# A convolutional linear-attention block: x loaded a second time by group, keys, values and queries projected in fp32 row halves, every engine's order rewritten

### What is the reference?

```python
x = x + block(_gn(x))
# block(x): res = x
xn = group_norm(x, gn1_w, gn1_b, 32)
qkv = einsum('oc,bchw->bohw', qkv_w, xn) + qkv_b      # 3 * 128 rows
q_norm = softmax(q * 16**-0.5, axis=pixels)           # 8 heads of 16
k_norm = softmax(k, axis=the 16 of a head)
context = einsum('bhdn,bhen->bhde', k_norm, v)
out = einsum('bhde,bhdn->bhen', context, q_norm)
out = einsum('oc,bchw->bohw', out_w, out) + out_b
out = group_norm(out, gn2_w, gn2_b, 1)                # over the whole image
return out + res
```

### Which lines change?

Nearly every line is new. In words:

- x comes twice: by channel as before (`x_sb`), and by group (`xg_sb`: a partition holds the two channels of one group of one image, 512 numbers; four images fill the 128 partitions). The loads of the two kinds alternate on SP. Pair 0's group statistics are one `bn_stats` on DVE, those of the others two ACT passes (`group_mean`, `group_squares`). After the power on POOL, one matmul with a 0/1 matrix (`spread_norm`) copies a group's four numbers to its channels, and two DVE operations (`coefficients`) finish them. `group_average`, `group_variance` and the split of x and of the weights are gone, and so are the stacking DMAs.
- The normalised pair (`affine`) is written by DVE for pair 0 and by POOL for the others; `residual` is on POOL too.
- Keys, values and queries of all pairs are fp32 matmuls with one image in each half of PE's rows. Each image's queries have a PSUM bank to themselves; their bias is no matmul but goes into the shift of the exponential (`query_shift`, POOL). Key sums are on DVE for pairs 0, 1 and 7, on POOL for the rest.
- Context and fold work on two halves of 64 columns, so the mask has 128 columns instead of 256. The output's mean comes from the sums of the queries (`means`), its variance from an ACT pass (`squares`); no `bn_stats` of the output.
- One output bank instead of two. The loop is gone: each engine's order is written out for all eight pairs.

The core of the diff, cut:

```diff
-GROUPED = ((0, 1), (1, 3), (3, 5), (5, 8))
+XN = "DPPPPPPP"
+DVE_SUMS = (0, 1, 7)
+            load_groups(0, 0, 1, rows(0))
+            load_channels(0, 0, 1)
+            sp.wait_ge(b_zero, 1)
+            sp.dma_start(brow[0:97:32, :], b_kv).then_inc(b_in, DMA)
+            load_groups(1, 0, 1, rows(1))
...
+            def affine(p):          # pool
+                affine_waits(pool, p)
+                nc.gpsimd.tensor_scalar(xn[:, p % 3, :], x_sb[:, p, :], coef[:, p, SCALE:SCALE + 1],
+                                        coef[:, p, SHIFT:SHIFT + 1], ALU.mult, ALU.add).then_inc(xn_ready["P"], 1)
+            def query_shift(p):
+                pool.wait_ge(qmax_ready, p + 1)
+                nc.gpsimd.tensor_scalar(qshift[:, p % 2, :], nqmax[:, p % 2, :], qb[:], qb[:],
+                                        ALU.subtract, ALU.add).then_inc(qshift_ready, 1)
+            # pool's order, pairs 2 to 6
+            query_shift(2) key_sums(2) affine(4) key_sums(3) query_shift(3) affine(5)
+            output_rstd(0) output_scale(0) output_rstd(1) output_scale(1) residual(4)
+            query_shift(4) key_sums(4) output_rstd(2) output_scale(2) affine(6) affine(7)
+            query_shift(5) key_sums(5) output_rstd(3) output_scale(3) key_sums(6) query_shift(6)
...
+            def squares(p):         # act
+                act.wait_ge(out_done, p + 1)
+                act.wait_ge(cb_ready, p + 1)
+                nc.scalar.activation(sq_junk[:], o_ps[:, 0:PIX], ACT.Square, bias=cb[:, p % 2:p % 2 + 1],
+                                     accum_out=sq[:, p % 2:p % 2 + 1]).then_inc(sq_ready, 1)
...
+            def project(p, first, last):     # pe: fp32, one image in each half of the rows
+                for chunk in range(CHUNKS):
+                    for image in range(2):
+                        nc.tensor.matmul(kv_ps[p % 2][:, image * CHUNKS + chunk, first:last, :, :],
+                                         xn[rows(image), p % 3, chunk * P:(chunk + 1) * P],
+                                         w_kv[rows(image), first * HIDDEN:last * HIDDEN], ...)
+            def queries(p):
+                wait(pe, qexp_ready, p)
+                for image in range(2):
+                    ins = nc.tensor.matmul(q_ps[:, image, 0:PIX], w_q[rows(image), :], xn[rows(image), p % 3, :],
+                                           start=True, stop=True, skip_group_check=True)
+            def context(p):
+                for image in range(2):
+                    for chunk in range(CHUNKS):
+                        blk = image * CHUNKS + chunk
+                        for half in range(2):
+                            cols = slice(half * HALF, (half + 1) * HALF)
+                            ins = nc.tensor.matmul(ctx_ps[cols, image, :], vs[:, p % 2, blk, cols],
+                                                   ek[:, p % 2, blk, cols], ...)
+            # pe's order at the start, and that of a middle pair
+            warm_up(9) spread_norm(0) warm_up(4) output_bias_mean() keys(0) queries(0) warm_up(3)
+            spread_norm(1) values(0) keys_values(1) warm_up(2) spread_norm(2) context(0) queries(1) folds(0) ...
+            outputs(2) keys_values(5) context(3) variance(2) folds(3) queries(5) means(3) outputs(3)
...
+            # dve's order at the start, in the middle and at the end
+            power_inputs(1) key_max(0) key_shift(0) coefficients(1) query_max(0) key_sums(0) key_norm(0)
+            scale_values(0) key_max(1) coefficients(2) key_shift(1) mask_context(0) query_max(1) query_norm(0)
+            key_sums(1) key_norm(1) scale_values(1) key_max(2) ...
+            key_max(3) coefficients(3) key_shift(3) key_norm(2) scale_values(2) ... key_norm(3) scale_values(3)
+            key_max(4) coefficients(4) key_shift(4) query_max(4) finish(0) ...
+            key_max(7) query_norm(6) key_shift(7) mask_context(6) query_max(7) key_sums(7) key_norm(7)
+            scale_values(7) finish(4) mask_context(7) query_norm(7) fold_copy(7) finish(5) centring(7)
+            weighted_centring(7) variance_eps(7) finish(6) finish(7)
```

More of the change, by code:

```diff
@@ new lines, in _ @@
+            key_exp(0)
+            group_mean(4)
+            group_squares(3)
+            fold_column()
+            query_exp(0)
+            group_squares(4)
+            key_exp(1)
+            fold_copy(0)
+            query_exp(1)
+            centring(0)
+            centred(0)
+            squares(0)
+            key_exp(2)
+            query_exp(2)
+            fold_copy(1)
+            variance_eps(0)
+            key_exp(3)
+            centring(1)
+            squares(1)
+            centred(1)
@@ new lines, in _ @@
+            variance_eps(1)
+            query_exp(3)
+            fold_copy(2)
+            centring(2)
+            key_exp(4)
+            squares(2)
+            centred(2)
+            query_exp(4)
+            variance_eps(2)
+            fold_copy(3)
+            centring(3)
+            key_exp(5)
+            squares(3)
+            query_exp(5)
+            centred(3)
+            fold_copy(4)
+            variance_eps(3)
+            key_exp(6)
+            centring(4)
+            centred(4)
@@ L417, in _ @@
+            squares(4)
+            fold_copy(5)
+            query_exp(6)
+            centring(5)
+            squares(5)
+            centred(5)
+            key_exp(7)
+            variance_eps(4)
+            fold_copy(6)
+            variance_eps(5)
+            centring(6)
+            query_exp(7)
+            squares(6)
+            centred(6)
+            variance_eps(6)
+            squares(7)
+            centred(7)
         @block.tensor
         def _(pe):
[L419 to L424 removed]
@@ new lines, in _ @@
+            means(0)
+            queries(2)
+            context(1)
+            keys_values(3)
+            spread_norm(3)
+            folds(1)
+            variance(0)
+            means(1)
+            outputs(1)
+            queries(3)
+            context(2)
+            variance(1)
+            keys_values(4)
+            folds(2)
+            spread_norm(4)
+            queries(4)
+            means(2)
+            outputs(2)
+            keys_values(5)
+            context(3)
+            variance(2)
@@ L925 @@
+            finish(5)
+            centring(7)
+            weighted_centring(7)
+            variance_eps(7)
+            finish(6)
+            finish(7)
 def kernel(**inputs):
```

1374 lines of the change are left out of this document (675 added, 699 removed).

### Where does the old version spend its time?

One profiled execution on the slowest core, in us unless ns is written; L12 is line 12 of the kernel. 1 busy time (PEld: TensorE's weight loads), 2 busy tenths in 40 slices (PEclk: granted clock), 3 DMA queues, 4 the chain that ended last, 5 costly groups with the idle time before them and its releaser, 6 DMA issues. The chain is left out here.

```text
span 62.8 us, 1204 instructions
## 1 busy us (share of the span) xinstructions
PE 52.4 (83%) x315; PEld 40.9 (65%) x315; DVE 48.8 (78%) x178; ACT 33.1 (53%) x88; POOL 27.1 (43%) x54
## 2 busy tenths in 40 slices
PE   0999999797969989999999999999994599975300
PEld 0777575472739939959959959959953469923300
DVE  0049999999999999599799799799779993546430
ACT  0080412745146747789689689469439940290120
POOL 6004093089349853765765765725603000060020
PEclk9999999999999999999999999999999965555555
DMA  0799200021303123304403504400200002002202
GB/s 0 189 309 386 101 0 0 0 53 33 81 5 84 42 52 83 84 0 98 129 29 94 144 12 104 139 12 0 80 3 10 0 0 84 5 0 84 84 0 84
DMA packets 4602, 4.24 MB, mean 67 GB/s; under 512 B 626, under 2 KB 4596, under 8 KB 4596
## 3 DMA queue, kind: packets, MB, share of 16 engines
q1 hardware_dynamic: 4160, 3.67, 20.9%
q10 hardware_dynamic: 436, 0.50, 2.4%
HBM read 1.55 MB, written 1.05 MB: 41 GB/s over the span
## 5 line engine op out<-in xcount | busy, mean ns | idle before, releaser
L476 PEld LDWEIGHTS c_ps<-ek,vs 128*128 128x128 f32 x64 | 8.5, 208 | 3.7 <-DVE vs L747 2.7
L476 PE MATMUL c_ps<-ek,vs 128*128 128x128 f32 x64 | 10.1, 306 | 0.8 <-DVE vs L747 0.7
L286 POOL TENSOR_TENSOR orstd<-ve,minus_half 128x1 f32<-128x1 f32 x8 | 4.4, 551 | 14.0 <-DVE ve L812 14.0
L424 PE MATMUL c_ps<-ones 128*128 128x512 f32 x21 | 8.3, 528 | 1.7 <-POOL ones L243 1.7
L328 ACT ACTIVATE xn<-x_sb,coef_b,coef_a 128x256 f32<-128x256 f32 x8 | 4.7, 594 | 7.2 <-DVE coef_b L663 5.2
L248 POOL TENSOR_TENSOR rstd<-pow_in,minus_half 128x4 f32<-128x4 f32 (+2 forms) x4 | 4.1, 1018 | 10.2 <-DVE pow_in L642 10.2
L367 ACT ACTIVATE fold<-c_ps,rq 128x64 f32<-128x64 f32 x16 | 4.1, 310 | 7.3 <-PE c_ps L487 7.2
L354 ACT ACTIVATE eq<-q_ps,nqmax 128x256 f32<-128x256 f32 x16 | 7.3, 463 | 0.0
L386 ACT ACTIVATE tt<-o_ps,tm,par_avg 128x256 f32<-128x256 f32 x8 | 4.4, 562 | 5.4 <-DVE ve L812 5.4
L706 DVE TENSOR_REDUCE kmx<-kv_ps 128x32 f32<-128x512 f32 x8 | 5.5, 682 | 2.1 <-PE kv_ps L447 2.1
L344 ACT ACTIVATE ek<-ek 128x512 f32<-128x512 f32 x8 | 5.0, 631 | 3.8 <-DVE ek L714 3.7
(11 more groups left out here) (74 smaller groups left out, 118.7 us busy)
## 6 DMA issues: line engine op xcount, KB each, us to landing
xt<-split SPq DMA_DIRECT2D x24, 64.0 KB, 2.0
out_dram<-res SPq DMA_DIRECT2D x8, 128.0 KB, 1.7
x_sb<-x_dram SPq DMA_DIRECT2D x2, 256.0 KB, 4.1
x_sb<-x_dram SPq DMA_DIRECT2D x1, 384.0 KB, 4.9
w_all<-weights_dram ACTq DMA_DIRECT2D x1, 224.0 KB, 4.1
mats<-matrices_dram ACTq DMA_DIRECT2D x1, 192.0 KB, 4.7
x_sb<-x_dram SPq DMA_DIRECT2D x1, 128.0 KB, 2.3
par_avg<-params_dram ACTq DMA_DIRECT2D x1, 66.5 KB, 2.5
```

The source lines that it names most:

```text
L424: nc.tensor.matmul(to, ones[:, 0:128], ones[:], start=True, stop=True, skip_group_check=True)
L476: ins = nc.tensor.matmul(ctx_ps[:, image * HIDDEN:(image + 1) * HIDDEN], vs[:, r, cols], ek[:, r, cols], start=(blk == 0), stop=(chunk == ...
```

### How long did it take before?

| | |
|---|---|
| median of 3 runs | 63.16 us (63.13 to 63.82) |
| profiled execution, span from the first to the last instruction | 62.8 us |
| busy: PE, PEld, DVE | 52.4, 40.9, 48.8 us |
| busy: ACT, POOL | 33.1, 27.1 us |
| mean granted TensorE clock | 0.905 |

### What was expected?

It took the middle as a loop through nearly full PE and DVE, start and end as dependent steps. 62.8-4.65-1.2-5.4=51.55 of span, with 0.36 around it, gave 52.0 us; range 48.5 to 57.5.

### Faster or slower?

The edit saved 14.8% of the run time.

| | before | changed |
|---|---|---|
| median of the runs beside each other | 63.49 us (63.13 to 64.71, 4 runs) | 54.58 us (53.79 to 55.24, 4 runs) |
| ratio, 95% interval | | 0.8519 [0.8433, 0.8604] |
| a second set of runs, nothing edited | 64.54 us (63.13 to 64.72, 11 runs) | 55.02 us (54.44 to 55.32, 6 runs) |
| ratio, 95% interval | | 0.8669 [0.8579, 0.8759] |
| profiled execution: time, span | span 62.8 | 53.79, 52.0 |

Both kernels have two levels of time (spans of 60.6 to 62.0 and of 62.6 to 64.1 before, of 52.0 to 52.6 and of 53.2 to 53.5 after), and each ratio leaves out the executions that stand over 1.5% above the fastest of their set, so that it is not the quotient of the medians.

A forecast was written before the change was run, and what follows sets the result against it.

The forecast's parts named there:

- Around the span: Time outside the profiled span: the median stands 0.36 above the span, and the same was taken after the change.
- Start: Until `key_max` of pair 2: dependent steps walked to `key_max(2)` at 16.85 instead of 21.5, gain 4.65.
- Middle, the sum: Five intervals between key maxima of pairs 2 and 7: PE sets 4.4 a pair, 22.0 against 23.2, gain 1.2.
- Drains: Rival: TensorE drains at each of seven shape changes, 0.28 instead of 0.1, a pair takes 5.7; 58.5 us, chance 0.10.
- POOL's rival: In the middle, POOL becomes the bound with affine and residual: a pair costs 5.1, 3.5 more, 55.5 us; chance 0.13.
- End: From `key_max(7)` to the end of the span: 12.7 against 18.1, gain 5.4, with 0.6 added for half clock.
- Clock: Rival: TensorE's clock falls at pair 2, PE takes 7.4 a pair, 68 us, slower; chance 0.05. Expected: 1.00 until 43.
- Tables: Rival: `squares` needs its own ACT tables, two loads a pair, ACT from 3.3 to 5.9; 67 us, slower; chance 0.03.
- No difference: Rival: start and end stay as long as they are, only the middle gains; 62.0 us, chance 0.03.

The follow-up runs named there:

- the profiled late rise: The changed kernel run again without any edit; its profiled execution, 54.98 us, has the clock's first record at 1.00 at 10.6 us; median of that set 55.02 us.
- the two kernels with the clock held: Sixteen warm-up matmuls added to the last part of the kernel before, 63.28 us; four added around pair 7's context and folds in the changed kernel, 55.0 us.

### Why was the prediction right in its mechanism and 2.6 us low?

52.0 was predicted, 54.58 measured, within the range. The three parts, for the profiled execution of 53.79:

| | predicted | measured | difference |
|---|---|---|---|
| start, to `key_max(2)` | 16.85 | 17.42 | +0.57 |
| middle, to `key_max(7)` | 22.05 | 22.11 | +0.06 |
| end, to the end of the span | 12.7 | 12.48 | -0.22 |
| around the span | 0.36 | 1.78 | +1.42 |

With rounding these make 1.8; the other 0.8 is how far this execution lies below the median. Two of the other three, 54.96 and 55.24, have spans of 53.2 and 53.4, as the profiled late rise has; that they are late rises too is inferred.

- **Around the span** is the mis-sized term. 0.36 was the median of some runs less the span of another execution. Every execution with both numbers shows about 1.8: 53.79 and 52.0, 64.65 and 62.8, 63.19 and 61.4. The profiled execution of before was one of about 64.6 us, not of 63.16. With 1.8 in place of 0.36 the same sum gives 53.4.
- **Start.** `key_max(0)` was predicted at 8.55 and came at 8.61, in part by luck: the first group load landed at 3.68, not 3.07, and xn was written at 7.30, not 6.65, but PE was in its warm-ups until 7.6. The missing step is in `key_max(1)`, 13.38 instead of 12.6: the walk went through DVE's and PE's orders, and gave the key sums of pair 0 no wait; on ACT `key_exp(0)` stood behind a statistics pass of the last load. Moving it gave 0.49 of the 0.78 back. That `key_max(2)` did not follow shows that the start has several chains of nearly one length.
- **Middle, the sum.** 4.42 an interval, as predicted, but the terms are other ones. By the distances above: keys and values 1.30 (predicted 1.1), queries 0.64 (0.44), context 0.61 (0.7), means and variance 0.41 without the wait (0.5), folds 0.37 (0.45), outputs 0.56 (0.55), together 3.9 with the changes of tile shape inside the distances, where the prediction had 3.74 and 0.7 for the changes. Two of the five intervals also hold a `spread_norm` on PE (26.03 to 26.56, 0.53), 0.2 on average, which the sum did not have; the 0.3 that is left are waits. So the total is right partly because a price too high and two things left out cancelled.
- **Drains.** In the rows of PE above, a group of another tile shape starts 0.06 to 0.15 before the end of the one ahead (queries end at 27.26, means start at 27.20). The Trainium skill, "TensorEngine Tiling (Array Packing)", key properties, says that a change of tiling mode drains TensorE. By the prediction's price of a full drain an interval would be 5.7; 4.42 decides against that price here. It does not show that nothing drains: the profile's ends of matmuls are modelled, and keys and queries took 0.2 more each than the prediction's steps.
- **PE sets most of the middle.** More work on PE came out at 0.34 of 0.54 per pair; less work on POOL did nothing, twice. But PE was busy 20.57 of 22.11, not all of it, and the key maxima of pairs 4 and 7 follow other VectorE work without waiting for PE's keys. VectorE was busy 18.43, and no run took work off it, so its share in the middle is untested. POOL's rival falls, though its `tensor_scalar` took 0.554 (0.5 taken), and `query_shift` 0.415, twice the 0.2 taken from a tiny addition: two of the one, one of the other and the scale (0.216) add 0.34 a pair, which was hidden.
- **End.** 12.48 against 12.7; 5.7 less than before, of which the shorter chain is 4.2 (16.31 less 12.09, the two kernels with the clock held) and the clock the rest. The 0.6 added for half clock was 0.38.
- **Clock.** It fell at 46.1, after 43 as predicted, following stretches with PE busy 0.56, 0.69 and 0.57 of 1.00. That it could also rise late, and cost 1.2 us of span, was in no term of the sum; what makes it late stays open. As a fall in the middle, the rival did not occur; one added wait in each pair set it off.
- **Tables.** One load of 1.283 us, none for the square. The Trainium skill, "ScalarE: Activation LUTs", table sets, has a load for each switch of set; the row shows that no switch happened.
- **No difference.** It held start and end to be as long as before; they gave 9.8 of the 10.8 us. Which of the rewritten steps gave the 4.1 of the start and the 4.2 of the end no run takes apart; that rests on the steps' times in the traces.

### What carries over to other kernels?

Take span and time from the same execution before adding what lies around the span: the median belongs to other executions, and here that alone was more than half of the error. Walk the written order of every engine in a start, each wait on a load included, not only of the two busiest. A chain of waits that names an engine is a suspicion; the proof is to take work off it, and where nothing moves, to add some to the next.

### What did the runs show of the hardware?

- Two fp32 matmul groups in the two row halves run at the same time: 0.70 for both images' queries, 0.59 for one image's alone, 1.42 when the second waits for the first.
- TensorE's clock rose at 4.3 to 5.3 us in some profiles of the changed kernel and its variants and at 10.1 to 13.5 in others (the changed kernel itself: 5.1 and 10.6), and in one it stayed down for 13.7 us in which PE was busy 13.6 (27.1 to 40.8).
- POOL's power on one column took 0.55 alone and 0.76 with a VectorE operation on 256 columns beside it; `tensor_scalar` on 1 column 0.343, on 2 columns 0.415, on 256 columns 0.554, so most of it is a fixed part.
